# Scores of two heads in the two row halves of the array, with bias and routing products rearranged, in a four-layer kernel

**Trace summary.** The page is one execution under the profiler, slowest core; times in us unless marked ns, Lnnn a source line. Parts: engine busy times, 40 slices in busy tenths (PEclk is TensorE's granted clock), DMA queues, the critical chain, the costliest instruction groups (busy, mean ns, idle before and its releaser), DMA issues. The chain is left out here.

```text
span 1944.7 us, 42808 instructions
## 1 busy us (share of the span) xinstructions
PE 1594.6 (82%) x12584; PEld 1117.4 (57%) x12585; DVE 1146.1 (59%) x3797; ACT 897.2 (46%) x2117; POOL 579.6 (30%) x830
## 2 busy tenths in 40 slices
PE   0789889977999949998994888888875958888887
PEld 0556656643344437777993566566654736666665
DVE  3677777744556433424442777777761246777774
ACT  0466666642444424334552554555541314455554
POOL 0011111111444336551222234444532013333431
PEclk9999999987999969998997787888886978999999
DMA  6422233319930000001224433333301324434542
GB/s 224 98 67 66 65 73 74 77 29 290 290 111 1 1 1 32 25 32 52 62 62 129 97 89 88 87 86 82 85 14 55 117 68 92 93 82 98 103 84 50
DMA packets 213918, 162.06 MB, mean 83 GB/s; under 512 B 21981, under 2 KB 196927, under 8 KB 213414
## 3 DMA queue, kind: packets, MB, share of 16 engines
q1 hardware_dynamic: 197360, 134.01, 26.9%
q0 software_dynamic: 10496, 19.31, 4.1%
q10 hardware_dynamic: 5942, 7.24, 1.1%
HBM read 69.11 MB, written 92.80 MB: 83 GB/s over the span
## 5 line engine op out<-in xcount | busy, mean ns | idle before, releaser
L472 ACT ACTIVATE prob<-T 128x384 f32<-128x384 f32 (+1 forms) x768 | 364.2, 525 | 129.7 <-PE T L291 95.2
L250 PE MATMUL S<-tri,ident_b 128*128 128x256 bf16 x512 | 152.1, 297 | 100.8 <-DMA stack<-parts_dram 58.4
L574 DVE TENSOR_REDUCE rowmax<-S 128x1 f32<-128x128 f32 x512 | 144.5, 282 | 135.2 <-PE S L269 132.4
L575 DVE TENSOR_REDUCE rowmax<-S 128x1 f32<-128x256 f32 x512 | 211.2, 412 | 0.0
L577 DVE TENSOR_REDUCE rowmax<-S 128x2 f32<-128x512 f32 x256 | 164.5, 684 | 51.9 <-PE S L273 51.9
L313 PE MATMUL O<-prob,vaug 128*32 128x256 f32 (+1 forms) x3072 | 187.6, 364 | 1.4 <-ACT prob L472 1.4
L696 POOL TENSOR_TENSOR X<-X,gated 128x256 f32<-128x256 f32 (+1 forms) x48 | 35.2, 732 | 412.4 <-DVE gated L637 411.2
L250 PE MATMUL T<-tri,ident_b 128*128 128x256 bf16 x512 | 148.8, 291 | 2.7 <-DMA stack<-shift 1.8
L269 PE MATMUL S<-stack 65*128 65x256 bf16 x512 | 150.8, 294 | 0.0
L289 PE MATMUL T<-stack 128*128 128x256 bf16 x512 | 147.9, 289 | 0.0
L460 ACT ACTIVATE oTn<-O 128x256 f32<-128x256 f32 x192 | 73.4, 382 | 147.9 <-PE O L313 147.0
(11 more groups left out here) (404 smaller groups left out, 3964.2 us busy)
## 6 DMA issues: line engine op xcount, KB each, us to landing
stack<-parts_dram SPq DMA_DIRECT2D x192, 192.0 KB, 4.2
parts_dram<-parts SPq DMA_DIRECT2D x96, 192.0 KB, 2.3
sparse_x<-zeros SPq DMA_DIRECT2D x1, 16896.0 KB, 61.8
sparse_y<-zeros SPq DMA_DIRECT2D x1, 16896.0 KB, 121.9
parts_dram<-parts SPq DMA_DIRECT2D x96, 128.0 KB, 1.9
parts_dram<-parts SPq DMA_DIRECT2D x96, 64.0 KB, 1.6
prob<-sparse_x SPq DMA_DIRECT2D x72, 64.0 KB, 1.8
sparse_y<-prob POOLq DMA_DIRECT2D x72, 64.0 KB, 1.8
```

Of the source, the lines that this page charges most:

```text
L250: pe.matmul(bank[:, 0:384].rearrange("p (a c) -> p a c", a=3)[:, 0:3:2, :], m.ident_b[:, :], m.tri2[:, tri, :, :], start=True, stop=False, ...
L472: act.activation(m.prob[:, h % PRING, 0:W], m.T[h % 2][:, 0:W], ACT.Exp, scale=scale)\
L574: dve.tensor_reduce(m.rowmax[:, 0, h:h + 1], S[:, 0:128], AX.X, ALU.max)
L575: r = dve.tensor_reduce(m.rowmax[:, 1, h:h + 1], S[:, 128:384], AX.X, ALU.max)
```

**Timings so far.**

| what | value |
|---|---|
| time, median of 3 | 1947.42 us |
| profiled execution's own time / span | 1947.08 us / 1944.7 us |
| TensorE (PE) busy | 1594.6 us, 82% |
| VectorE (DVE) busy | 1146.1 us, 59% |
| ScalarE (ACT) busy | 897.2 us, 46% |
| GpSimd (POOL) busy | 579.6 us, 30% |
| TensorE's granted clock, mean | 0.916 |

**Computes.**

```python
# s: layer 0 attention, layer 1 a gated scan, layer 2 latent attention (causal), layer 3 rotary attention (causal)
scores = jnp.einsum('bhnd,bhmd->bhnm', Q, K) * scale      # 16 heads of 8 dimensions
attn = jax.nn.softmax(scores, axis=-1)
out = jnp.einsum('bhnm,bhmd->bhnd', attn, V)
# f: layer 0 a dense SwiGLU, layer 1 eight experts for every token weighted by gates,
#    layer 2 two shared experts and the best 2 of 8 routed ones, layer 3 the best 2 of 8 with a capacity
h = relu(einsum('nm,emh->enh', cont, We1) + be1)          # layer 1, 64 -> 128
h_s = experts(u, W1_s, b1_s, W2_s, b2_s).sum(-2); h_r = (gk * experts(u, W1_r, b1_r, W2_r, b2_r)[top 2]).sum(-2)
```

**Change tried.** The stack holds two heads above each other: one from partition 0, one from partition 64, so a stack has 8 slots of two heads. Scores of a pair of heads are issued alternately for the two halves, with 48 rows (64 for the transposed ones). Masks stay one matmul per head over all 128 rows. In layer 3, `lag` goes from 1 to 2 (scores and the shift one slice further on), and its shift for half 0 is sent behind all three parts. The heads' order in the weights changes to fit (`ORDER`). Layer 1 pairs its experts' first products in the same way and moves `be1` into the activation and `dec_b` into one bfloat16 product; the routing turns the scaled rows only, has its bias as one bfloat16 product and its counts in bfloat16, normalizes one turn earlier, and the routed experts' second bias is added when the result is copied.

```diff
-        lag = 1 if causal else 2
+        lag = 1 if causal and not rope else 2
         shift_slice = (4 + lag, lag)
-        shifts_after = 1 if rope else 3
+        shifts_after = 3
...
                         for o in range(2):
-                            sp.dma_start(m.stack[o][u][0:ROWS, hs:hs + HEADS // 2, :].rearrange("p h n -> p (h n)"),
-                                         m.parts_dram[u, o].rearrange("s d x -> (s d) x")[:, width * half:width * (half + 1)])\
-                              .then_inc(stacks_in[half].sem, 16)
+                            for r in range(2):
+                                at, first = HALF_ARRAY * r, width * (2 * half + r)
+                                sp.dma_start(m.stack[o][u][at:at + ROWS, slots, :].rearrange("p h n -> p (h n)"),
+                                             m.parts_dram[u, o].rearrange("s d x -> (s d) x")[:, first:first + width])\
+                                  .then_inc(stacks_in[half].sem, 16)
...
+            def scores(b, u, pair):
+
+                if pair % 4 == 0:
+                    pe.wait_ge(stacks_in[pair // 4].sem, stacks_in[pair // 4].at(b, "half"))
+                if pair:
+                    pe.wait_ge(max_dve.sem, max_dve.at(b, f"h{2 * pair - 1}"))
+                elif exists(b - 1):
+                    pe.wait_ge(max_dve.sem, max_dve.at(b - 1, f"h{HEADS - 1}"))
                 if causal:
+                    for i in range(2):
+                        score_mask(m.S[i], 0)
+                for k in range(TT):
+                    for i in range(2):
+                        at, slot = head_rows(2 * pair + i, ROWS)
+                        rows, cols = m.stack[0][u][at, slot, P * k:P * k + P], m.stack[1][u][at, slot, :]
+                        if causal:
+                            out, cols = (m.S[i][:, 128:384], cols) if k else (m.S[i][:, 0:128], cols[:, 0:128])
+                            mm = pe.matmul(out, rows, cols, start=False, stop=(k == TT - 1), skip_group_check=True)
+                        else:
+                            mm = pe.matmul(m.S[i][:, N * k:N * k + N], rows, cols, start=True, stop=True)
+                        if k == TT - 1:
+                            mm.then_inc(score_pe.sem, 1)
...
-                pe.matmul(HB[e % 2][:, :], w.We1[:, e, :], w.contT[b % 2], start=True, stop=True).then_inc(in_pe.sem, 1)
+                for i in range(2):
+                    pe.matmul(HB[i][:, :], w.We1[C * i:C * i + C, pair, :], w.contT[b % 2][C * i:C * i + C, :],
+                              start=True, stop=True).then_inc(in_pe.sem, 1)
...
-                for k in range(G):
-                    mm = pe.matmul(m.F[u][:, P * k:P * k + P], w.gT[u][:, P * k:P * k + P], w.b2x[:, :],
-                                   start=False, stop=True, skip_group_check=True)
-                mm.then_inc(out_pe.sem, 1)
+                pe.matmul(m.F[u][:, :].rearrange("p (k c) -> p k c", k=G), w.ones_b,
+                          w.b2_parts.unsqueeze(1).broadcast_to([P, G, P]),
+                          start=False, stop=True, skip_group_check=True).then_inc(out_pe.sem, 1)
...
-                    dve.tensor_copy(w.y_out[r], OUT[q][:, 0:P]).then_inc(y_dve.sem, 1)
+                    dve.tensor_tensor(w.y_out[r], OUT[q][:, 0:P],
+                                      w.b2_all[:, bass.ds(e, 1), :].rearrange("p a n -> p (a n)"), ALU.add)\
+                       .then_inc(y_dve.sem, 1)
```

More of the change, by code:

```diff
@@ L21 @@
 ROWS = SLOTS * HD
-SHIFT_ROW = 65
-SCORE_ROWS = 65
+HALF_ARRAY = 64
+ORDER = [8 * a + 2 * j + r for a in range(2) for r in range(2) for j in range(4)]
 SLICES = 8
@@ L201, in send_shifts @@
                 sp.wait_ge(shift_act.sem, shift_act.at(b, f"half{half}"))
-                hs = HEADS // 2 * half
                 for r in range(2):
-                    sp.dma_start(m.stack[0][u][SHIFT_ROW + r:SHIFT_ROW + r + 1, hs:hs + HEADS // 2, :],
+                    row = HALF_ARRAY * r + ROWS
+                    sp.dma_start(m.stack[0][u][row:row + 2, 4 * half:4 * half + 4, :],
                                  m.shift[half][8 * r:8 * r + 8, :]).then_inc(shift_in[half].sem, 16)
@@ L252, in score_mask @@
                           start=True, stop=False, skip_group_check=True)
[L254 to L264, removed]
-                if causal:
[L266 to L274, removed]
@@ new lines, in scoresT @@
+            def scoresT(b, u, pair):
+                if pair % 4 == 0:
+                    pe.wait_ge(shift_in[pair // 4].sem, shift_in[pair // 4].at(b, "half"))
+                if pair:
+                    pe.wait_ge(exp_act.sem, exp_act.at(b, f"h{2 * pair - 1}"))
+                elif exists(b - 1):
+                    pe.wait_ge(exp_act.sem, exp_act.at(b - 1, f"h{HEADS - 1}"))
+                if causal:
+                    for i in range(2):
+                        score_mask(m.T[i], 1)
+                for k in range(TT):
+                    for i in range(2):
+                        at, slot = head_rows(2 * pair + i, HALF_ARRAY)
+                        rows, cols = m.stack[0][u][at, slot, :], m.stack[1][u][at, slot, P * k:P * k + P]
+                        if causal:
+                            out, rows = (m.T[i][:, 256:384], rows[:, 128:256]) if k else (m.T[i][:, 0:256], rows)
+                            mm = pe.matmul(out, cols, rows, start=False, stop=(k == TT - 1), skip_group_check=True)
+                        else:
+                            mm = pe.matmul(m.T[i][:, N * k:N * k + N], cols, rows, start=True, stop=True)
+                        if k == TT - 1:
+                            mm.then_inc(scoreT_pe.sem, 1)
@@ L339, in body @@
                         if b is not None and 0 <= pair < HEADS // 2:
-                            scores(t, b, u, 2 * pair)
-                            scores(t, b, u, 2 * pair + 1)
+                            scores(b, u, pair)
                     for b, half in ((cur, 1), (nxt, 0)):
@@ L582, in body @@
                                 hs = HEADS // 2 * half
-                                high, both = m.maxparts[:, half, :, 0:8], m.rowmax[:, :, hs:hs + 8]
+                                parts = m.maxparts[:, half, :, :].rearrange("p k (r i j) -> p k r i j", r=2, i=2)
+                                high, low = parts[:, :, :, 0, :], parts[:, :, :, 1, :]
+                                both = m.rowmax[:, :, hs:hs + 8].rearrange("p k (r j) -> p k r j", r=2)
                                 dve.wait_ge(max_dve.sem, max_dve.at(b, f"h{h}"))
@@ L588, in body @@
                                 dve.wait_ge(shift_dve.sem, shift_dve.at(b, f"high{half}"))
-                                dve.tensor_tensor(m.maxparts[:, half, :, 8:16], both, high, ALU.subtract)\
+                                dve.tensor_tensor(low, both, high, ALU.subtract)\
                                    .then_inc(shift_dve.sem, 1)
@@ L827, in body @@
                             for k in range(G):
-                                mm = pe.matmul(m.M[:, K * k:K * k + K], w.xnT[:, P * k:P * k + P], w.router[:, :],
+                                mm = pe.matmul(m.M[:, K * k:K * k + K], w.xrT[q][:, P * k:P * k + P], w.router[:, :],
                                                start=True, stop=True)
                             mm.then_inc(M.ready, 1)
[L831 to L835, removed]
-                                mm = pe.transpose(m.O[:, P * k:P * k + P], w.xr[q][:, k, :], m.ident[:, :])
-                            mm.then_inc(xrT_pe.sem, 1)
                 if cur is not None:
                     biases(cur, u)
-            turns(pe, body, count=PAIRS, start=-1)
+            turns(pe, body, count=PAIRS)
             pe.wait_ge(place_dve.sem, place_dve.at(PAIRS - 1, "counts"))
-            pe.matmul(m.O[:, 0:K], m.ones[:, :], w.counts[:, 0, :], start=True, stop=True).then_inc(total_pe, 1)
+            pe.matmul(m.O[:, 0:K], w.ones_b, w.counts[:, 0, :], start=True, stop=True).then_inc(total_pe, 1)
         @block.scalar
@@ L946, in place, with constants @@
                    .then_inc(Q.sem, 1)
[L948 removed]
+            def constants():
+                C = const_dve
                 dve.memset(w.counts[:, :, :].rearrange("p k e -> p (k e)"), 0.0)
[L951 to L956 removed]
+                dve.memset(w.ones_b, 1.0)
+                dve.tensor_copy(w.upto_b, m.upto[:, :])
+                dve.tensor_scalar(w.router[:, :], w.router[:, :], 0.5, None, ALU.mult)
+                dve.tensor_tensor(w.b2x[:, :], w.b2s[:, 0, :], w.b2s[:, 1, :], ALU.add).then_inc(C.sem, 1)
+                dve.wait_ge(C.sem, C.at(0, "sum"))
+                dve.tensor_copy(w.b2_parts, w.b2x[:, :]).then_inc(C.sem, 1)
+                dve.wait_ge(C.sem, C.at(0, "high"))
+                dve.tensor_tensor(w.b2x[:, :], w.b2x[:, :], w.b2_parts, ALU.subtract).then_inc(C.sem, 1)
+                dve.wait_ge(C.sem, C.at(0, "rest"))
+                dve.tensor_copy(w.b2_parts[32:33, :], w.b2x[32:33, :])
```

(122 more changed lines are left out.)

205 lines of the change are left out of this document (88 added, 117 removed).

**Forecast.** It took TensorE as the limit in layer 0's attention (busy 324 of 365 us). Gains of 30 + 10 + 30 + 15 + 8 = 93 us off 1947 gave 1854 us, 8 times in 10 between 1800 and 1905.

**Effect.** Slower: a run takes 0.86% more time than it did.

The changed kernel takes 1965.28 us, the median of 15 runs (1956.31 to 1972.43), against 1946.96 us for the kernel before (15 runs, 1939.15 to 1959.24): a ratio of 1.0086, 95% interval 1.0066 to 1.0106. The forecast was 1854 us. The profiled execution took 1963.97 us, with a span of 1961.8 us. The mean granted clock of TensorE went from 0.916 to 0.89.

The account below looks back on a forecast made before the run.

Parts of the forecast that it names:

- about half of that, 60 us less: Layer 0: 1024 score matmuls of about 0.12 us, 120 us in all, should take 60 us less side by side in row halves.
- the wait for both maxima takes back only half of the gain: Layer 0: as a pair waits for both maxima of the pair before and VectorE works 266 us, 30 of 60 us kept.
- a gain of 10 us: Layer 2: some 45 us of TensorE's work goes; with TensorE and VectorE waiting back and forth at clock 0.84, 10 us kept.
- waits by pairs and a falling clock: Attention layers: strongest way to the other side, with halves not overlapping, giving 1997 us; slower at all had chance 0.04.
- the halves do not overlap: Attention scores: condition of the slower case, in which the side-by-side matmuls save nothing; slower had chance 0.04.
- 50 us lost: Whole kernel: the slower case's loss net of layer 3's stack wait, giving 1997 us; slower had chance 0.04.
- 0.4 us in each of 380 slices: Three attention layers: in the slower case, pair waits add about 0.4 us to each of roughly 380 slices of their turns.
- 30 us for the later scores (the lag) and lighter matmuls together: Layer 3: some 45 us of TensorE's work goes and later scores remove a 24.6 us stack wait; 30 us kept.
- half-clock matmuls behind each of twelve such waits: Layer 3: each of twelve stack waits, 24.6 us in all, was taken to be followed by matmuls at half the clock.
- 15 and 8 us: Layer 1: pairing experts' first products (67.6 us) saves 15 us; routing: fewer transposes and a cheap bias product may give 8.
- the additions cost little: New bias additions, with four more stack transfers per batch, were said to cost little next to the gains.

**Why the prediction was wrong.**

**The main cause.** The rebuilt scores cost 60 us: with them alone put back, the kernel takes 1905.01 us in place of 1965.28. Issuing two heads together behind both heads of the pair before is 35 us of that (1939.57 us with full-height matmuls issued by pairs). The other 26 us come with the half-height matmuls, 9 us of them in layer 0, and there they are TensorE's clock (for the rest no run takes the clock apart from other costs): with useless matmuls added in layer 0's waits its half-clock time fell from 41.0 to 3.4 us, the layer from 361.6 to 346.1 us and the kernel to 1946.31 us. The same work in the kernel with full-height matmuls by pairs, whose steady turns were at full clock, gained nothing (1942.66 against 1939.57 us).

**The step that failed first: "about half of that, 60 us less".** The forecast took a group of four score matmuls at their distance, 0.12 us each, and halved it. The overlap is real (the four start within 0.123 us in place of 0.328), but the first starts 0.205 us behind the full-height matmul ahead of it, where 0.109 was usual, and the next full-height one 0.199 us behind the last. Of 0.205 us saved, 0.186 go to the two changes of height. Groups that follow each other at once share them and save more: with the same issue by pairs, a turn of layer 0 at full clock (one batch) has 19.1 us of TensorE's time outside its waits with halves and 20.2 us at full height. That is 1.1 us a turn, or 18 us in 16 turns, not 60, and of it only 0.3 us a turn, 5 us in all, made the turn shorter (23.0 against 23.3 us). The Trainium skill says in "TensorEngine Tiling (Array Packing)", section Key Properties, that a change of the tiling mode, as against one of the tile, drains TensorE. The trace agrees, with about 0.09 us on each side.

**The step that failed second: that the wait for both maxima takes back only half of the gain.** The wait is larger than the gain: with full-height matmuls, issue by pairs alone takes layer 0's turn from 22.6 to 23.3 us at full clock, and its waits for the maxima from 1.4 to 10.6 us in 166 us. Layer 2, where the forecast kept a gain of 10 us, goes from 352.5 to 369.6 us by it, in part by half-clock time (109 to 123 us). VectorE needs both banks of a pair in turn, and as long as TensorE waits for the second, it does nothing for the first. The wait for both and the alternating order of the two heads were not tried apart.

**The clock.** The forecast named waits by pairs and a falling clock as the way to a slower kernel and gave it 0.04. Its other condition, that the halves do not overlap, did not hold, and it was not needed. Its sum for that case, 50 us lost, does not follow from its own terms: 0.4 us in each of 380 slices is 152 us, or 127 less the stack wait. Layer 0 of the kernel before ran its steady turns at 2.4 GHz with TensorE busy 324 of 365 us. With the halves, seven of twelve steady turns had time at 1.2 GHz in them, 3.4 or 6.8 us, and were longer by 1.5 or 2.9 us (23.0, 24.5, 25.9 us). Full-height matmuls issued by the same pairs had none in their steady turns. Halves issued by head, each behind its own bank, had it again (51.2 us at half clock in layer 0, kernel 1963.05 us), although the waits for the maxima fell there from 14.5 to 3.5 us in 166 us, so these waits alone are not what the clock fell for. What in the half-height matmuls it fell for is not shown. In layer 2, where half-clock time is 171 us against 123 us at full height, useless work was not tried, and that the clock is the loss there is argued only.

**Layer 3** was forecast at 30 us for the later scores (the lag) and lighter matmuls together, and became 14 us shorter. The lag alone gave 16 us (1927.3 against 1943.4 us): it took away a wait of 29 us in 14 turns for the stacks and brought one of 21.5 us in 16 for the shift, and 21 us of half clock went. The forecast had read half-clock matmuls behind each of twelve such waits; the clock's records show them behind four. The rebuilt scores took from the gain again: layer 3 is 299.9 us long with the scores put back, 307.3 with full-height matmuls by pairs and 308.9 with the halves.

**Layer 1 and the routing** were forecast at 15 and 8 us. From its first instruction to its last, layer 1 went from 277.8 to 262.1 us, as forecast, and the routing from 166.3 to 146.8, more than forecast. Layer 2's experts, which now add a bias, went from 159.6 to 166.9 us, where the forecast said that the additions cost little; no run has them alone. The same pairing by halves pays in layer 1, since the matmuls there are longer: an expert's product is two passes of 0.43 us, so four passes are 1.72 us, and two products side by side take 0.54 us from the first pass to the last and 0.52 more to the next instruction, about 1.06 us, with 0.09 us more on the way in. Over 32 pairs that is about 18 us of TensorE's time, by these steps. No run has this pairing without layer 1's other edits, so how much of the 15.7 us is its own is not shown.

**What to carry to other kernels.**

Price a tiling of the array by the distance from the last full-height matmul to the next one, not by the matmuls inside: a group must be long against the 0.09 us at each end, so pair long products or put many short ones in a row between two changes of height. Before handing banks over in pairs, look at which engine drains them one by one. And when work is taken from an engine whose clock was steady at full rate, look at the clock of every turn afterwards, since a stage can get longer by the clock alone.

**What the runs showed of the hardware.**

- Useless work made a kernel faster: 15 matmuls of 256 columns a turn of layer 0 turned 1965.28 us into 1946.31 us, while the same work where the steady turns were already at full clock left 1939.57 us at 1942.66 us.
- Two half-height matmuls in different row halves start 3 to 7 ns apart. The Trainium skill, "TensorE: Matmul & The Clock Gate", section "Measured speedup vs the span model", gives about 4 ns of issue per further tile, which agrees. For four matmuls of 256 columns between two full-height ones, the two changes of height took nine tenths of what this saved.
- Matmuls of different row halves start out of program order. Issued by head, the second head's first matmul comes behind both of the first head's, and with both banks free it started 6 or 7 ns behind the first of them and over 0.1 us ahead of the second; with its bank still in use, both of the first head's ran, 0.12 us apart, and it came behind them.
- The clock fell in layer 0 without longer waits: with halves issued by head TensorE waited 2.0 us a turn, against 1.9 us in the kernel before, and had 51.2 us at half clock against 3.4.
- Half-height fp32 passes of 512 columns side by side are 0.53 us apart, where full-height ones are 0.43 us apart, so the overlap in layer 1 gains less than a factor of two.
